# The prologue of an attention and mixture-of-experts kernel in another order: the chain of the first latent unit, three transfer queues, an early row maximum, a later second norm

### What does this kernel compute?

```python
h = batchnorm(relu(windows(x, 5) @ W + b))            # statistics over all 128 sequences
# latent attention ("unit 0"): low-rank q and kv, layer-normed, plus a rotary part, causal
z = layernorm(h); cq = layernorm(z @ W_dq); ckv = layernorm(z @ W_dkv)
Q, Qr = cq @ W_uq, rope(cq @ W_qr);  K, V = split(ckv @ W_ukv);  Kr = rope(z @ W_kr)
h = h + softmax(causal([Q, Qr] @ [K, Kr].T * scale)) @ V @ W_o.T
x = layernorm(h)                                       # the "second norm"
gated = top-2 gate over 8 experts, from softmax((x @ gate_Wk.T + bk) @ queries.T)
for e in 8 experts ("units 1 to 8"):                   # all experts, on all tokens
    qkv = x @ Wqkv[e].T + bqkv[e]
    x1 = layernorm(x + attention(qkv) @ Wo[e].T + bo[e])
    y = layernorm(x1 + gelu(gelu(x1 @ W1[e].T + bf1[e]) @ W2[e].T + bf2[e]))
    h = h + y * gated[e]
```

### Which lines change?

It reorders the prologue on all five engines. In the first latent unit the projections of q and k come ahead of the rotary projection on TensorE, and their three-way split ahead of the rotary part on ScalarE; VectorE takes over the difference for q and the low rotary part, and turns the rotary of group 1 inside the first two steps. The rotary k transfers of group 0 go from ScalarE's queue to GpSimd's. The k transfers of expert unit 1 have their top part moved from ScalarE's queue to SyncE's. After the latent steps the row maximum of the first expert step comes ahead of the split of unit 2's k. The second norm of group 1 (`a_norm2_out(1)`), its transposition (`a_xT(1, 5)`) and the copy (`a_xT_out(1, 5)`) go into the third and fourth step of the loop of group 0, and ScalarE's table load at the start of the loop is left out for group 0. The counts of `idle_turns` change. Unchanged context is cut.

```diff
...
         second_chain = Chain(second[:, 0:C], second_h, second_cat, second[:, C:2 * C], second[:, 2 * C:3 * C],
-                             second[:, 3 * C:4 * C], (0, 1, (2, 3), (0, 1)), ahead_sigs[1], ahead_tiles[1], 5, 7, 6)
+                             second[:, 3 * C:4 * C], (0, 1, (2, 3), (6, 4)), ahead_sigs[1], ahead_tiles[1], 5, 7, 6)
...
                                ALU.subtract).then_inc(done.sem, 1)
+        def r_lows(eng, n):
+            eng.wait_ge(r_mid.sem, r_mid.at(n, 1))
+            eng.tensor_tensor(r_part[2][0:2 * HP, :], rotary_left[0:2 * HP, :], r_part[1][0:2 * HP, :],
+                              ALU.subtract).then_inc(r_low.sem, 1)
...
                     for side, parts, stack, ready, arrived in sides:
-                        if side and (q, unit) in ((0, 0), (0, 1)):
+                        if side and (q, unit) == (0, 0) or side and part and (q, unit) == (0, 1):
                             continue
...
+                stack_up(0, 0)
                 stack_rotary(0)
-                stack_up(0, 0)
                 stack_up(1, 0)
...
                 for e in range(E):
-                    m = pe.matmul(psum[:, 2 + e // 4, (e % 4) * D:(e % 4 + 1) * D], ecol("bv", e).to_broadcast([128, 128]),
+                    m = pe.matmul(psum[:, e // 4, (e % 4) * D:(e % 4 + 1) * D], ecol("bv", e).to_broadcast([128, 128]),
                                   wslice("wo", e), start=True, stop=True)
...
                 idle_turns(2, 7)
-                a_rope(0)
+                pe.wait_ge(catT_out.sem, catT_out.at(0, 1))
                 a_q(0, 5)
                 a_k(0, 7)
+                a_rope(0)
                 a_catT(1)
-                pe.wait_ge(rotary_done.sem, rotary_done.at(0, 1))
+                pe.wait_ge(rope_mul.sem, rope_mul.at(0, 1))
                 a_v(0)
-                a_rope(1)
+                value_bias()
+                idle_turns(4, 7)
+                pe.wait_ge(catT_out.sem, catT_out.at(1, 1))
                 a_q(1, 5)
...
                 a_k(1, 7)
-                value_bias()
-                pe.wait_ge(rope_mul.sem, rope_mul.at(1, 1))
-                idle_turns(9, 0)
+                idle_turns(4, 2)
+                pe.wait_ge(bias_done, 1)
                 score_max(*steps[0])
+                pe.wait_ge(v_out.sem, v_out.to(through(0, 0)))
+                a_rope(1)
                 for i, step in enumerate(steps):
-                    if i == 0:
-                        pe.wait_ge(bias_done, 1)
                     if i + 1 < len(steps):
...
                     scores_by_key(*step)
-                    if i == 0:
+                    if i == 1:
+                        pe.wait_ge(rope_mul.sem, rope_mul.at(1, 1))
                         a_v(1)
...
                 pe.wait_ge(max_done.sem, max_done.to(len(steps)))
-                idle_turns(8, 0)
+                idle_turns(6, 0)
                 score_max(*steps_of((0, 1))[0])
...
                         pe.wait_ge(v_out.sem, v_out.to(through(q, e + 1)))
-                        if (q, e) == (0, 0):
-                            pe.wait_ge(xT_done.sem, xT_done.at(1, 1))
                         if ahead and e in (5, 6):
...
                                 pe.wait_ge(x1T_done.sem, x1T_done.at(q, e - 1))
+                            if (q, e) == (0, 1):
+                                pe.wait_ge(xT_done.sem, xT_done.at(1, 1))
                             proj_k(q, e + 2, 5)
...
                         proj_v(q, e + 1, 4)
+                    if (q, e, b) == (0, 0, 3):
+                        pe.wait_ge(k_top.sem, k_top.to(through(0, 3)))
+                        a_xT(1, 5)
                     if b == 3 and e > 0:
...
                     scores_by_key(qq, unit, b, step)
-                    if (q, i) == (0, 0):
-                        pe.wait_ge(v_out.sem, v_out.to(through(0, 1)))
-                        a_xT(1, 5)
                     if (q, i) == (0, 2):
...
-            def stack_rotary_k(part):
-                ready = (r_top, r_mid, r_low)[part]
-                act.wait_ge(ready.sem, ready.at(0, 1))
-                for i, pair in enumerate(PAIRS):
-                    if pair[1] == part:
-                        act.dma_start(k_stack[0][STACK + i:STACK_R:len(PAIRS), 0:H * C],
-                                      r_part[part][HP:HP + ROPE, :]).then_inc(first_rotary_k, 16)
             def first():
...
                 a_latents(0)
+                top(0, 0, 0, 5)
+                top(0, 0, 1, 7)
+                mid(0, 0, 0)
+                mid(0, 0, 1)
+                stack_k(0, 0)
                 r_tops(0)
-                top(0, 0, 0, 5)
+                stack_k(0, 1)
                 r_mids(0)
-                stack_rotary_k(0)
-                top(0, 0, 1, 7)
-                stack_rotary_k(1)
-                mid(0, 0, 0)
-                stack_k(0, 0)
-                mid(0, 0, 1)
-                stack_rotary_k(2)
-                stack_k(0, 1)
                 stack_k(0, 2)
...
                 top(1, 0, 1, 7)
-                r_tops(1)
                 mid(1, 0, 0)
                 mid(1, 0, 1)
-                r_mids(1)
                 steps = steps_of((0, 0), (1, 0))
...
                     if i == 0:
+                        r_tops(1)
+                    if i == 1:
+                        r_mids(1)
                         a_v_out(1)
...
                 top(0, 1, 1, 4)
-                stack_k(1, 0)
                 mid(0, 1, 0)
...
                 stack_k(1, 1)
+                v_evac(0, 0, 5)
                 stack_k(1, 2)
-                v_evac(0, 0, 5)
                 top(0, 2, 0, 6)
+                top(0, 2, 1, 4)
                 mid(0, 2, 0)
-                top(0, 2, 1, 4)
                 mid(0, 2, 1)
-                a_xT_out(1, 5)
...
                         act.activation(gT[0:E, :], bank(4, E), ACT.Copy).then_inc(gT_done.sem, 1)
+                    if (q, e, b) == (0, 0, 3):
+                        a_xT_out(1, 5)
                     if ahead and b == 3 and e < E:
...
-                exp_log_table()
+                if q:
+                    exp_log_table()
                 for i, (qq, unit, b, step) in enumerate(steps):
...
                 a_norm1_out(1, 0, 0)
+                a_norm1_out(1, 1, 1)
+                rest(dve, 0, 0, 0)
+                rest(dve, 0, 0, 1)
                 a_rotate(0)
-                a_norm1_out(1, 1, 1)
+                low(dve, 0, 0, 1)
                 a_r_rest(0)
+                r_lows(dve, 0)
                 second_latents()
-                rest(dve, 0, 0, 1)
-                a_rotate(1)
-                low(dve, 0, 0, 1)
...
                     half = const["bo_rows"][:, i * 4 * D:(i + 1) * 4 * D]
-                    m = dve.tensor_tensor(half, psum[:, 2 + i, :], half, ALU.add)
+                    m = dve.tensor_tensor(half, psum[:, i, :], half, ALU.add)
                 m.then_inc(bias_done, 1)
+                row_max(*steps[0])
                 rest(dve, 1, 0, 1)
-                row_max(*steps[0])
-                low(dve, 1, 0, 1)
-                a_r_rest(1)
                 for i in range(len(steps)):
...
                         row_max(*steps[i + 1])
+                    if i == 0:
+                        low(dve, 1, 0, 1)
+                        a_rotate(1)
+                    if i == 1:
+                        a_r_rest(1)
                     if i == 6:
...
                 a_norm2(1, 7)
-                rest(dve, 0, 2, 1)
                 one, two = steps_of((0, 1))[:2]
                 row_max(*one)
-                a_norm2_out(1)
+                rest(dve, 0, 2, 1)
                 low(dve, 0, 2, 1)
...
                         gate_scores()
+                    if (q, e, b) == (0, 0, 2):
+                        a_norm2_out(1)
                     if (e, b) == (0, 3):
...
-            def r_lows(n):
-                pool.wait_ge(r_mid.sem, r_mid.at(n, 1))
-                pool.tensor_tensor(r_part[2][0:2 * HP, :], rotary_left[0:2 * HP, :], r_part[1][0:2 * HP, :],
-                                   ALU.subtract).then_inc(r_low.sem, 1)
             def rotary_k(n):
...
+                arrived = later_rotary_k if n else first_rotary_k
                 if n > 1:
                     pool.wait_ge(b_done.sem, b_done.to(G * through(0 if n == 2 else n - 1, 0)))
-                pool.wait_ge(r_low.sem, r_low.at(n, 1))
-                for part in range(3):
+                if n:
+                    pool.wait_ge(r_low.sem, r_low.at(n, 1))
+                for part, ready in enumerate((r_top, r_mid, r_low)):
+                    if n == 0:
+                        pool.wait_ge(ready.sem, ready.at(0, 1))
                     for i, pair in enumerate(PAIRS):
...
                             pool.dma_start(k_stack[parity(n, 0)][STACK + i:STACK_R:len(PAIRS), 0:H * C],
-                                           r_part[part][HP:HP + ROPE, :]).then_inc(later_rotary_k, 16)
```

(10 more changed lines are left out.)

### What did one profiled run look like?

How to read it: one execution, slowest core, us unless ns; L and a number is a source line. 1 busy time by engine, 2 the same in 40 slices (tenths; PEclk the granted TensorE clock), 3 DMA queues, 4 the chain that set the end, 5 groups by cost and what they waited for, 6 DMA issues and landing times.

```text
span 879.9 us, 25398 instructions; the slowest of 8 cores (874.4 to 879.9 us)
## 1 busy us (share of the span) xinstructions
PE 826.9 (94%) x10060; PEld 593.4 (67%) x10060; DVE 573.7 (65%) x1641; ACT 517.1 (59%) x956; POOL 301.6 (34%) x371
## 2 busy tenths in 40 slices
PE   7988896999999999999999999999999999999995
PEld 3436675888887545888885547888854578887542
DVE  3337554598675568787873677957646778666466
ACT  2432544767765466777745566776555676765542
POOL 0003402465460134555530144555112445542011
PEclk9999999999999999999999999999999999999998
DMA  6893504234340022334320023343100434341000
GB/s 153 186 283 128 140 16 133 66 103 113 94 123 3 0 69 80 104 105 116 97 74 1 18 80 91 101 130 98 51 1 17 112 82 108 107 113 28 0 1 12
DMA packets 71472, 73.38 MB, mean 83 GB/s; under 512 B 8970, under 2 KB 68330, under 8 KB 71098
## 3 DMA queue, kind: packets, MB, share of 16 engines
q1 hardware_dynamic: 68366, 69.75, 29.3%
q10 hardware_dynamic: 2124, 1.72, 0.8%
q0 software_dynamic: 864, 0.29, 0.2%
HBM read 16.45 MB, written 0.99 MB: 20 GB/s over the span
## 4 chain that ended last, share of the span: by engine, by line
PE 64%; DVE 16%; issue 10%; POOL 4%; ACT 3%; DMA 2%; ACTq 0%; DVEq 0%; POOLq 0%
PE psum L858 12%; PE psum L915 11%; PE psum L572 8%; PE psum L475 6%; PE psum L600 5%; PE psum L517 4%; DVE neg_max L1279 4%; PE psum L552 4%; PE psum L534 4%; PE psum L581 3%; DVE st L1255 3%; POOL rstd L1645 2%; DVE z_tok L1269 2%; PE psum L595 2%; PE psum L587 2%
## 5 line engine op out<-in xcount | busy, mean ns | idle before, releaser
L957 ACT ACTIVATE probs<-psum 121x484 f32<-121x484 f32 x288 | 150.3, 574 | 137.8 <-PE psum L572 119.1
L1279 DVE TENSOR_REDUCE neg_max<-psum 121x8 bf16<-121x968 f32 x144 | 167.2, 1161 | 45.0 <-PE psum L517 37.3
L1645 POOL TENSOR_TENSOR rstd<-veps,minus_half 121x4 f32<-121x4 f32 x64 | 64.6, 1010 | 250.8 <-DVE veps L1264 250.5
L1184 ACT ACTIVATE h1T<-psum,ecols 128x484 f32<-128x484 f32 x128 | 84.2, 664 | 86.8 <-PE psum L858 82.1
L915 PE MATMUL psum<-h1T,w 128*128 128x484 f32 x256 | 123.6, 569 | 0.0
L858 PE MATMUL psum<-x1T,w 128*128 128x484 f32 x256 | 123.6, 571 | 0.0
L534 PE MATMUL psum<-q_stack,k_stack 96*128 96x121 bf16 (+1 forms) x1152 | 110.4, 218 | 0.0
L552 PE MATMUL psum<-ident_b,neg_max 121*128 121x121 bf16 x1104 | 105.6, 218 | 0.5 <-DVE neg_max L1279 0.3
L517 PE MATMUL psum<-k_stack,q_stack 96*128 96x121 bf16 (+1 forms) x1152 | 87.1, 218 | 16.0 <-DVE neg_max L1279 14.8
L517 PEld LDWEIGHTS psum<-k_stack,q_stack 96*128 96x128 bf16 (+1 forms) x1152 | 69.6, 98 | 45.6 <-issue 25.3
L572 PE MATMUL psum<-probs,v_one 121*32 121x121 f32 x2304 | 87.9, 269 | 0.0
(11 more groups left out here) (176 smaller groups left out, 1372.8 us busy)
## 6 DMA issues: line engine op xcount, KB each, us to landing
q_stack<-q_part SPq DMA_DIRECT2D x216, 121.0 KB, 2.3
k_stack<-k_part SPq DMA_DIRECT2D x204, 121.0 KB, 2.4
x1T<-in_x SPq DMA_DIRECT2D x15, 468.8 KB, 5.8
w<-in_w SPq DMA_DIRECT2D x2, 2048.0 KB, 16.9
k_stack<-k_part ACTq DMA_DIRECT2D x12, 121.0 KB, 3.2
out<-acc SPq DMA_DIRECT2D x3, 242.0 KB
wo<-in_wo SPq DMA_DIRECT2D x1, 512.0 KB, 8.7
bo_rows<-in_bo_rows SPq DMA_DIRECT2D x1, 512.0 KB, 11.2
```

Of the source, the lines that this page charges most:

```text
L957: act.activation(probs[b % 2][0:T, half * C:(half + 1) * C], psum[0:T, 2 + half, 0:C], ACT.Exp, scale=MLA_SCALE if unit == 0 else EXP_SCAL ...
L1184: act.activation(h1T[:, c * C:(c + 1) * C], bank(c), ACT.Gelu, bias=ecol(f"bf1_{c}", e)).then_inc(gelu1_done.sem, 1)
L1279: dve.tensor_reduce(neg_max[b % 2][0:T, :].rearrange("p (a h) -> p a h", a=2), psum[0:T, 0:2, 0:C].rearrange("p a (h k) -> p a h k", h=HG) ...
L1645: pool.tensor_tensor(dst[0:T, 0:m], src[0:T, 0:m], minus_half[0:T, 0:m], ALU.pow).then_inc(rstd_sig.sem, 1)
```

### What were the times without the change?

| | |
|---|---|
| median of 3 runs | 881.77 us (880.84 to 884.6) |
| profiled execution, time | 881.74 us |
| profiled execution, span of the slowest core (core 1) | 879.9 us (cores 874.4 to 879.9) |
| mean granted TensorE clock, core 1 | 0.988 |
| PE matmul busy | 826.9 us, 94% of the span |
| DVE (VectorE) busy | 573.7 us, 65% |
| ACT (ScalarE) busy | 517.1 us, 59% |
| POOL (GpSimd) busy | 301.6 us, 34% |
| chain of work that ended last | PE 64%, DVE 16%, issue 10%, POOL 4%, ACT 3%, DMA 2% |

### Faster or slower?

Change in run time: -0.95%.

The changed kernel takes 874.54 us (median of 4 runs, 872.83 to 875.47), the kernel before, in 4 runs, 882.73 us. The ratio is 0.9905, with a 95% interval of 0.9876 to 0.9934, which is 5.8 to 10.9 us of 882.73.

The account below looks back on a forecast made before the run. No engine is full where the change acts: chains of short operations, transfers and engine order set the pace; behind it TensorE is full. Terms 0.5 + 7.5 - 1 = 7 us less gave 874.8 us, between 870.5 and 879.5.

Parts of the forecast that it names:

- The first exponential 7.5 us earlier: Between latent units and first expert unit: first expert exponential at about 146.4 us instead of 153.87, 7.5 us gained.
- The norm costs 1 us in the loop: Loop of group 0: second norm, transposition and copy come back inside it, partly in idle time, 1 us lost.
- The first scores 4 us earlier: Latent units: first scores at about 98 us instead of 101.77, 4 us earlier, not counted in full.
- Of this 0.5 us is left, as the second rotary part is late: Second latent unit's first step: possible at about 115 us, before at 115.13; early start mostly spent waiting, 0.5 us gained.
- The way to end slower: Late second rotary part holds latent steps some 5 us, norm and TensorE's half clock eat the rest: 883 us; chance 0.04.
- the second stretch: From the latent steps to the first expert exponential: the larger of the two stretches, 7.5 us gained.

Follow-up runs that it names:

- its first half alone: The kernel before with only the latent units' part of the change; ratio 1.0012 (0.9998 to 1.0027) to the kernel before.

### Why was the prediction right, but for one term?

The forecast was 874.8 us, from a sum of 7 us less; measured were 874.54 us, ratio 0.9905 (0.9876 to 0.9934), and the traces of one execution each find 6.4 us of the difference, counted from the start of the prologue on each core (its first instruction, the batch-norm aggregation). "Before" and "after" are medians of the 8 cores. Step by step:

**Main cause.** The gain comes from the stretch between the latent units and the first expert unit. From the last latent row maximum to the first expert exponential it took 27.2 us before and 19.6 after (medians of 8 cores). The kernel before with only that stretch changed ran at a ratio of 0.9917 (0.9894 to 0.9940), and its end, counted from the start of the prologue, was 6.1 us earlier against 6.4 for the whole change. With only the latent units' part changed the ratio was 1.0012 (0.9998 to 1.0027). Over all cores and runs the mean span of a core fell by 7.3 us with the whole change, by 7.5 with that stretch alone and by 0.1 with the latent units' part alone.

**"The first exponential 7.5 us earlier."** The prediction laid the row maximum, the second scores and the transposed scores end to end, with norm, copy and table load out of the way. This is what happened: against the last latent step the exponential comes 7.5 us sooner (27.2 to 19.6 us, 7.6 by these medians, and 7.5 by those counted from the start of the prologue). As a time of its own the exponential was forecast 80.5 us behind the start of the prologue (146.4 on core 1, which began at 65.9) and came at 81.4, 6.6 us earlier than before: from the scores to it the forecast had 3.8 us, and it took 3.7; the scores themselves were 1.0 us late, about what the latent units had lost. The gain has two causes that add. The row maximum no longer goes behind a split whose input ScalarE and GpSimd deliver late (with the order of the stretch alone changed: 4.3 us, of which about 1.0 is that the scores stood earlier; before they came directly behind idle matmuls of 3.62 us, and these were cut to 2.75 us, a share that was not tried alone). And the norm's copy and a table load of 1.28 us no longer stand in front of the exponential (with the norm later and the table load left out, alone: 3.4 us).

**"The norm costs 1 us in the loop."** From the first to the fifth expert exponential it takes 15.3 us with the norm inside and 14.7 without, 0.6 us more, so the term was too large by 0.4. Whether even this is the norm is not shown: single cores of the kernel before take 14.2 to 15.4 us, and where the granted clock was 1.00 over this piece, on six cores of kernels with the norm inside, it took 14.1 us, as little as on the quickest core without it. So at that clock the norm fits into idle time.

**"The first scores 4 us earlier."** They are 3.2 us earlier (36.2 us behind the start of the prologue before, 32.9 after).

**"Of this 0.5 us is left, as the second rotary part is late."** The wait was right, the term was not. The fifth step's scores do start 0.5 us earlier than before (48.9 us behind the start of the prologue instead of 49.4), held by the late transfers as forecast. GpSimd issues its six transfers only behind the low part of the rotary, in 3.35 us, and the last one takes 1.91 us to land; meanwhile TensorE stands idle for 3.47 us in front of the fifth latent step. The Trainium skill, in "DMA: Bandwidth & Descriptors", section "Anatomy of one DMA — SWDGE (gpsimd) path", puts a fixed cost of about 2.0 us on a transfer from this queue, most of it the wait for the write's receipt; the 1.91 us here, from the start of the last issue to its landing, for 15.1 KB, agree in size; the trace does not divide them. The fifth maximum came only 0.1 us earlier than before, so the early start was all spent. What the prediction left out of this term was the clock: after the 3.47 us of idle time TensorE's granted clock is 0.88 of full speed in the next 14 us, so part of that stretch ran at the half level, 1.2 GHz, and the rest at 2.4 GHz (1.00 in the stretch of the kernel before), and the fifth to the eighth step take 11.3 us instead of 10.2. The clock fell so on seven of the eight cores. On the one other core it stayed at 1.00 after 3.62 us of idle time, and the fourth to the eighth step took 17.9 us there against 19.2 to 19.4 on the others. The term was therefore not +0.5 but -0.9 at the eighth maximum. Two kernels show that the late transfers are the cause. With the rotary rows of the first group sent in their place, ready 15 us sooner, the fifth step did not wait, and the end came 4.5 us earlier than after the change (ratio 0.9860 to the kernel before). With only three of the six transfers issued ahead of the low part, the idle time was 1.75 to 1.91 us, the clock stayed at 1.00 on seven of eight cores, and the end came 2.5 us earlier than after the change (ratio 0.9866).

**The sum.** By the traces it is -0.9 + 7.5 - 0.4, the last being the difference of 6.6 and 6.2 at the first and fifth expert exponential, so 6.2 us at the fifth expert step and 6.4 at the end. The prediction was 1.4 us too hopeful in the latent units and 0.4 to 0.6 too dark for the loop, so a part of its nearness is two misses of opposite sign. The size of the whole is best told by the mean core of all runs, 877.2 us before (29 runs) and 869.9 after (4): 7.3 us, against 7 forecast. The medians of the slowest core differ by 8.2 us because the slowest core scatters: in three sets of runs the same kernel before had 882.73, 881.71 and 883.50 us, the last two with one and the same mean core. The forecast started from 881.77, so that its 874.8 lies 0.3 us from the measured 874.54 is in part luck.

**The way to end slower** named a second rotary part that holds the steps by 5 us together with a fall of the clock. Both happened, on a smaller scale: 3.2 us more between the fourth and the fifth maximum, and 1.1 us by the clock. They ate the early start and 0.9 us beyond it, but took nothing from what the second stretch gains.

### What carries over to other kernels?

An early start is worth only what the next unit's data allow: before pulling a chain forward, look for the transfer that the step after next waits for, and where its last part is made. When several small transfers go through one queue, issue those whose data are ready before the operation that makes the last part; here that change of order was worth 2.5 us at the end of one execution, and 3.2 us by the mean core of 4 runs. At a border between two stages, put first on each engine what the next stage's first step needs, and let the rest (splits for the unit after it, a norm that is read four steps later) go behind it; ask of each engine separately, since the new order with the norm and the table load left in place still had ScalarE's copy and load in front of the exponential.

### What did the runs show of the hardware?

An idle time of 3.47 us on TensorE was followed by a granted clock of 0.88 over the next 14 us and 1.1 us more in three steps; 1.91 us in the same place were followed by a clock of 1.00 and no loss. But the length of the idle time alone did not decide it. Of the 16 cores that were idle there for 3.5 to 3.6 us (the whole change, and its first half alone) 15 fell to 0.88 or 0.89 and one did not; of the nine cores idle for 1.87 to 2.17 us, in three kernels, six fell and three did not, one of the six at 1.89 us beside one at 1.91 that did not. Where the idle time in that place was 1.78 us or less, no core fell behind it. Shortening that wait by 1.6 us gave back 2.5 us at the end. The table load ahead of the first expert exponential took 1.28 us on core 1 before, and ScalarE was idle for 0.02 us ahead of it and 0.01 us behind it. Six issues of a 15.1 KB transfer kept GpSimd's stream for 3.35 to 3.51 us, 0.56 to 0.59 us for each, as long as half of one of its 1.1 us operations. The same prologue began between 60.8 and 65.9 us of the span on different cores and runs, up to 5.1 us apart, which is nearly the size of the change; without a common zero on each core the slowest cores of two traces could not have been compared.
